# Layer 0's first turns: another order of copies and exponentials, a shorter lead of the transposes, a moved table load and filler products

## The diff under test

ScalarE's load of the exponential table stands ahead of the row copy instead of behind the last `high`. LEAD is 2 instead of 3. Ahead of the loop TensorE does `build(0)`, six products of 512 columns whose result nobody reads (bank 5 is overwritten by the first output group), then `build(1)`. ScalarE does `evacuate(0)`, then in turn 0 `exps(0)`, `evacuate(1)`, and goes on as before.

```diff
-        LEAD = 3
+        LEAD = 2
...
+            def keep_warm(n):
+
+                for _ in range(n):
+                    nc.tensor.matmul(PS[:, 5, :], hi[:, 0:P], hi[:, 0:CH], start=True, stop=True)
+
             cosines(0)
             cosines(1)
             pe.wait_ge(s["low_ready"], 3)
-            for g in range(LEAD):
-                build(g)
+            build(0)
+            keep_warm(6)
+            build(1)
             for n in range(NTURN):
...
             xhat(0)
+            nc.scalar.preload_act_table_set("exp_and_others")
             act.wait_ge(s["ln_row_ready"], 1)
             nc.scalar.copy(mid[0:NT, 0:P], PS[0:NT, 7, 0:P]).then_inc(s["row_copied"], 1)
             xhat(1)
...
-            nc.scalar.preload_act_table_set("exp_and_others")
             act.wait_ge(s["bias_ready"], 1)
             act.wait_ge(s["row_stored"], 16)
             guard(0)
             guard(1)
-            for g in range(LEAD):
-                evacuate(g)
+            evacuate(0)
             for n in range(NTURN):
                 exps(n)
+                if n == 0:
+                    evacuate(1)
                 if n + 2 < NTURN:
                     guard(n + 2)
                 if n + LEAD < NTURN:
```

## The program it belongs to

```python
norm2 = jnp.linalg.norm(x, axis=1, keepdims=True)
cos = beta * (x @ x.T) / (norm2 @ norm2.T + 1e-07)
masked = cos + (1.0 - adj) * -1000000000.0
P = jax.nn.softmax(masked, axis=1)
x = _layernorm(x + P @ x)
```

## The kernel as it stood

| | |
|---|---|
| time, median of 3 runs | 1428.53 us (1427.75 to 1428.55) |
| the profiled execution | 1428.62 us, its span 1426.8 us |
| TensorE busy over the span | 1292.1 us (91%) |
| ScalarE busy over the span | 985.3 us (69%) |
| VectorE busy over the span | 1158.1 us (81%) |
| TensorE busy from 20 to 24 us / 24 to 28 us | 3.76 / 0.75 us |
| granted TensorE clock from 20 to 28 / 28 to 32 / 32 to 36 / 36 to 40 us | 1.00 / 0.55 / 0.60 / 1.00 |
| TensorE busy from 40 to 240 us | 198.34 of 200 us |

### Profiler output for the unedited kernel

One profiled execution on the slowest core, in us unless ns is written; L12 is line 12 of the kernel. 1 busy time (PEld: TensorE's weight loads), 2 busy tenths in 40 slices (PEclk: granted clock), 3 DMA queues, 4 the chain that ended last, 5 costly groups with the idle time before them and its releaser, 6 DMA issues.

```text
span 1426.8 us, 24052 instructions
## 1 busy us (share of the span) xinstructions
PE 1292.1 (91%) x9467; PEld 940.8 (66%) x9467; DVE 1158.1 (81%) x1912; ACT 985.3 (69%) x1442; POOL 134.5 (9%) x93
## 2 busy tenths in 40 slices
PE   7999999999999999848788879479999999988997
PEld 5777777777777755443222222179999999637886
DVE  5777877877877723586999999899999999998994
ACT  6888888888888311156899999967888656555003
POOL 1000000000000000002544455300000000000000
PEclk9999999999999899967888898889999999999999
DMA  6455555555554100012343445586776776200002
GB/s 180 148 162 164 162 165 162 156 170 163 156 162 136 37 1 1 1 63 93 133 142 130 134 140 163 182 275 236 237 251 230 244 242 224 93 1 1 1 1 60
DMA packets 150511, 192.65 MB, mean 135 GB/s; under 512 B 9526, under 2 KB 121055, under 8 KB 149983
## 3 DMA queue, kind: packets, MB, share of 16 engines
q1 hardware_dynamic: 150206, 190.58, 41.5%
q0 software_dynamic: 192, 0.54, 0.1%
HBM read 147.02 MB, written 44.07 MB: 134 GB/s over the span
## 4 chain that ended last, share of the span: by engine, by line
PE 44%; DVE 26%; ACT 21%; issue 7%; DMA 1%; SPq 0%; DVEq 0%; ACTq 0%
PE PS L724 15%; PE PS L697 10%; PE PS L972 8%; DVE arena L2051 7%; DVE arena L2043 5%; PE PS L775 5%; ACT arena L1260 4%; ACT arena L1246 4%; ACT PS L1266 4%; ACT arena L1294 3%; ACT PS L1254 2%; PE PS L681 2%; DVE scal L1472 2%; PE PS L793 2%; DVE arena L1653 1%
## 5 line engine op out<-in xcount | busy, mean ns | idle before, releaser
L724 PE MATMUL PS<-A,arena 128*128 128x129 f32 x2048 | 261.9, 281 | 5.0 <-DVE arena L1653 5.0
L922 PE MATMUL PS<-T,arena 128*128 128x129 f32 x2048 | 246.0, 277 | 15.0 <-DVE arena L2051 14.9
L922 PEld LDWEIGHTS PS<-T,arena 128*128 128x128 f32 x2048 | 237.3, 193 | 18.4 <-issue 15.8
L724 PEld LDWEIGHTS PS<-A,arena 128*128 128x128 f32 x2048 | 240.4, 193 | 7.3 <-DVE arena L1653 5.8
L1294 ACT ACTIVATE arena<-arena,scal 128x512 f32<-128x512 f32 x256 | 170.3, 713 | 80.9 <-DVE arena L2043 80.8
L1653 DVE TENSOR_TENSOR arena<-arena,adjT 128x1024 f32<-128x1024 f32 x128 | 156.8, 1225 | 82.7 <-ACT arena L1124 82.3
L875 PE MATMUL PS<-T 128*128 128x512 f32 (+1 forms) x288 | 177.8, 703 | 38.5 <-DVE arena L1983 38.2
L697 PE MATMUL PS<-T 128*128 128x512 f16 x768 | 187.5, 380 | 0.0
L1643 DVE SCALAR_TENSOR_TENSOR arena<-arena,PS 128x1024 f32<-128x1024 f32 x128 | 156.3, 1221 | 21.4 <-PE PS L697 8.1
L1117 ACT ACTIVATE arena<-arena,scal 128x512 f32<-128x512 f32 x256 | 169.2, 710 | 0.0
L1124 ACT ACTIVATE arena<-arena,par 128x1024 f32<-128x1024 f32 x128 | 159.0, 1242 | 0.3 <-DVE arena L1643 0.3
(11 more groups left out here) (205 smaller groups left out, 1643.7 us busy)
## 6 DMA issues: line engine op xcount, KB each, us to landing
arena<-in_adj_dram SPq DMA_DIRECT2D x128, 512.0 KB, 3.6
A<-factor SPq DMA_DIRECT2D x128, 512.0 KB, 4.5
factor<-arena SPq DMA_DIRECT2D x136, 256.0 KB, 2.6
arena<-row_scalar SPq DMA_DIRECT2D x14, 256.0 KB, 4.0
A<-in_x_dram SPq DMA_DIRECT2D x4, 512.0 KB, 6.1
x_spill<-A SPq DMA_DIRECT2D x1, 2048.0 KB, 6.2
h_spill<-arena SPq DMA_DIRECT2D x4, 512.0 KB, 4.2
T<-h_spill SPq DMA_DIRECT2D x4, 512.0 KB, 5.2
```

Source lines behind the costliest of these rows:

```text
L724: last = nc.tensor.matmul(out_group(c, k), ring[n % NR][:, at:at + P], X1[:, J, :], start=(J == 0 and k in (0, KT - 1)), stop=(J == NT - 1 ...
L922: last = nc.tensor.matmul(out2(c)[:, k // 2, k % 2, :], wbuf[n % NW][:, at:at + P], Trow1[:, J, :], start=(J == 0 and k % 2 == 0), stop=(J ...
```

## Expected

The prediction took TensorE to bound layer 0's loop, so gains ahead of it reach the end: 3.3 (start) + 1.3 (clock) - 0.2 (transposes) = 4.4 us, giving 1424.2 us, range 1422.8 to 1426.8.

## Measured

About level: a run takes 0.27% less time than it did.

| | before | after |
|---|---|---|
| time, median of 11 runs each | 1428.35 us (1426.65 to 1430.74) | 1424.69 us (1422.95 to 1426.70) |
| the profiled execution, its span | 1428.62, 1426.8 us | 1423.07, 1421.3 us |
| ratio after / before | | 0.9973, 95% interval 0.9964 to 0.9982 |

The kernel became faster by 3.66 us by the medians; the interval of the ratio makes that 2.6 to 5.1 us. The two profiled spans stand 5.5 us apart, which is more than the medians, so the spans are not used to size terms.

A forecast was written before the change was run, and what follows sets the result against it.

The forecast's parts named there:

- The copies: Ahead of layer 0's loop on ScalarE: two of three adjacency copies, 0.59 us each with 0.57 us waiting, leave; 2.3 us.
- The table load: On ScalarE before the loop: the 1.28 us load moves into the row copy's 1.06 us wait, leaving about 1.1 us.
- what the prediction had named against itself: Before the loop: guards wait for row loads anyway; with clock losses, everything is given back, near 1430 us; no separate chance.
- The start: Path to layer 0's loop: first exponentials about 3.3 us earlier, near 25.3 us, and first masked products near 28.0 us.
- The clock and the filler: TensorE, first to second masked products: six fillers and a shorter gap mostly keep 2.4 GHz, gaining 1.3 of 1.9 us.
- A turn itself keeps all its waits, and loads are as far ahead as before: Inside layer 0's loop: the change leaves each turn's waits and the loads' lead unchanged; no loss counted.
- the 0.2 us counted for the transposes that move into the loop: One set of transposes moves from TensorE's idle start into the loop it bounds, costing about 0.2 us.

## Review

### Why the prediction was right, and which of its steps missed

**The main cause** of the gain is the shorter path on ScalarE to the first exponentials, and its largest part is the two adjacency copies. In the kernel before, three copies stood ahead of the first exponentials, and two of these had to wait for TensorE's transposes; the change takes two away from that place. With the copies alone put back (a lead of three again), and the early table load and the filler kept, the first exponentials came 2.31 us later counted from the first guard, and the kernel took 1426.04 us with a ratio to before of 0.9994 (0.9985 to 1.0004), against 1424.69 us and 0.9973 (0.9964 to 0.9982) with the whole change. The table load adds 0.79 us, read off the traces, and the shorter lead, which goes with the copies, takes 0.94 us back. Together these do not account for all of the 3.66 us, as the sum below shows. The forecast was 1424.2 us, in a range of 1422.8 to 1426.8, faster; the measured 1424.69 us is near it, though its sum counted a clock term that not every execution has and left out a loss in the last turns.

**The copies: right.** The prediction took off 2.3 us for two copies of 0.59 us with waits of 0.57 us each; the runs gave 2.31.

**The table load: mechanism right, size too large.** The prediction counted about 1.1 us of the 1.28 us, because the load goes into a wait of 1.06 us that ScalarE had ahead of the row copy. The row copy did move by 0.20 us (15.58 to 15.78). But the guards then waited 0.53 us for the row loads, and the first guards came 0.83 us earlier. With the load alone put back to its old place, the guards began 1.32 us behind the last `high` instead of 0.53, so it was worth 0.79 us. The wait that it was to fill was itself one execution's: 1.06 us in the first trace of before, 0.49 in its second, none with the filler alone. The early load ends near 15.8 us in each of the four traces that have it, so beside these two it holds the row copy up by 0.8 and 1.3 us, and in those four traces the guards wait 0.53 to 0.84 us for the row loads; that they would wait was what the prediction had named against itself. Over the traces whose clock was full up to the guards, these began at 23.31 and 23.40 us with the late load and at 22.48 to 22.90 us with the early one: 0.4 to 0.9 us. The Trainium skill, "ScalarE: Activation LUTs", section "What ACT_TABLE_LOAD costs", gives about 1283 ns for the load, and the trace agrees (1.28 us); the page's further 1380 ns for a drain don't show here, and the measurement decides: the instruction ahead of the load ends at 14.46 us, the load runs from 14.48 to 15.76 us, and the row copy begins at 15.78.

**The start: right.** Together the prediction had the first exponentials 3.3 us earlier, near 25.3, and the first masked products near 28.0; they came 3.14 us earlier, at 25.42, and at 28.14. The prediction's own two terms, 1.1 and 2.3 us, add up to 3.4; measured they are 0.83 and 2.31 us.

**The clock and the filler: this step failed.** The prediction counted 1.3 us of the 1.9 us that turns 0 and 1 stood too far apart, and held that the filler products with a shorter gap would keep 2.4 GHz. The low clock at this place (0.55 from 28 to 32 us) belonged to the one profiled execution: a second trace of the unchanged kernel had 1.00 there, and its low stretch (0.57) from 20 to 24 us, with turns 0 and 1 3.38 us apart. Without the filler the new kernel kept its clock at 1.00 and took 1424.93 us, ratio 0.9978 (0.9968 to 0.9988); the filler alone in the old kernel took 1428.16 us, ratio 1.0009 (0.9995 to 1.0022). So no run shows a gain by the filler. The Trainium skill, "TensorE: Matmul & The Clock Gate", Part 1, says of the slow products with which a kernel starts that their number differs from run to run of the same kernel. In the two traces of the unchanged kernel it is a slow stretch behind one at full clock, and its place differs. How often each order of work meets a low clock in these microseconds was not measured: four traces with the early table load show none in the first 40 us, and of four with the late load two show one from 20 to 24 us, one shows one from 28 to 36 us, and one shows none. So it is open whether the change, by its early table load, also makes the low clock rarer; what is shown is only that the filler isn't needed for the full clock.

**"A turn itself keeps all its waits, and loads are as far ahead as before": true in the middle, false at the end.** From 40 to 240 us TensorE works 198.33 of 200 us, 198.34 before. But in the tail the last adjacency copy came to stand ahead of the exponentials of turn 126, and turn 126 began 3.31 us behind turn 125 instead of 2.47. That takes 0.84 us from the gain, a term that the prediction put at nothing; the 0.2 us counted for the transposes that move into the loop measured 0.10 (5.03 us ahead at turn 1, 4.93 at turn 125). With the exponentials of turn 126 put ahead of that copy the distance was 2.38 us. TensorE then met a second wait, 0.86 us for the load of the finished rows, which is issued only after the last transposes and so had also come a turn later. From turn 1 to the transposes behind the loop it was 434.50 us with that swap and 434.43 without, and in whole time the swap measured 0.9977 (0.9964 to 0.9990), no better than without it.

**The sum.** Predicted: 3.3 + 1.3 - 0.2 = 4.4 us. Traced against the first trace of before: 3.13 + 1.90 - 0.10 - 0.84 = 4.09 us at the end of the loop; against its second trace, 464.92 - 462.27 = 2.65 us. The interval of the measured gain, 2.6 to 5.1 us around 3.66, holds both. The terms of the path alone give less: 3.13 - 0.10 - 0.84 = 2.19 us, below that interval. The rest, 1.5 us by the medians, is shown by no run. The low clock of the kernel before may have given it, as it cost 1.9 us in one trace of before and 0.4 us in the other, but how often and where it falls is not known. The nearness of the forecast is thus in part luck: it counted 1.3 us for a clock term that differs from one execution to the next, 0.3 us too much for the table load, and nothing for the 0.84 us of the tail.

Behind layer 0 nothing can be read of the change: from turn 126 to the end of the span it is 960.4 us in the trace of before, 959.0 after, 960.6 without the filler and 961.6 with the filler alone, and over all eight traces it goes from 957.7 (the copies put back) to 961.6 us, a scatter of 3.9 us between executions.

### What to carry to other kernels

Ahead of a loop that one engine bounds, write down the chain to its first result and take out each step that the first result doesn't need: two copies with their round trips were worth 2.3 us here, read off the timeline to 0.1 us, and the shorter lead that allowed it gave 0.94 us of that back (0.10 in the loop, 0.84 behind it). A shorter lead moves work at both ends of a loop, so read the last two turns as well as the first: there a copy slipped ahead of the last exponentials, and a load came a turn later. Take a second trace of the same kernel before a low clock, or a wait that something is to be put into, is counted as a term, and time a filler by itself before it is kept.

### What the runs showed of the hardware that was not expected

One unchanged program had TensorE's low clock at two different places of its first 40 us in two executions: 0.55 from 28 to 32 us in one, 0.57 from 20 to 24 us in the other, with the full clock from 24 to 32 us although TensorE worked only 1.83 and 2.22 of each 4 us there. The place decided the cost: 1.9 us between turns 0 and 1 in the first, and only 0.44 us at the first masked products in the second (31.71 against 31.27). There the last transposes of the scaled rows took 1.53 instead of 1.09 us, and the last `high`, which stands on ScalarE ahead of the guards and waits for these transposes, began 0.43 us later (21.41 against 20.98); the cosines of 4.04 instead of 2.75 us cost nothing more.
